# Moving the value projection to another place among the slots of a batch in a fused attention layer

## What was changed

Only the slots of some side jobs change. The value projection of the next batch (two parts, each three matmuls of TensorE, then a copy by ACT) goes from slots 44 and 46 to slots 20 and 22. The turns of the embedding, the six parts of the narrowing (the second feed-forward matmul) and the mean, square and variance of the statistics go one slot later, the square and the variance keeping their distances from the mean.

```diff
 AT_EMB = (34, 35)
-AT_EMB_TURN = (36, 37)
-AT_FC2 = (38, 39, 40, 41, 42, 43)
-AT_V = (44, 46)
+AT_EMB_TURN = (37, 38)
+AT_FC2 = (39, 40, 41, 42, 43, 44)
+AT_V = (20, 22)
 AT_NORM_TURN = (46, 47)
 ...
-AT_MEAN, AT_SQUARE, AT_VAR = 38, 40, 41
+AT_MEAN, AT_SQUARE, AT_VAR = 39, 41, 42
```

## The program it belongs to

```python
h = concatenate([patches(x) @ w_tok.T + b_tok, table[x_txt]], axis=1)        # 8 x 708 x 128
qkv = (layernorm(h) @ Wqkv).reshape(B, N, 3, HEADS, HEAD_DIM)                # v: the value projection
content = einsum('bhnd,bhmd->bhnm', q + u_bias, k)
pos_score = relative_shift(einsum('bhnd,mhd->bhnm', q + v_bias, pe @ Wpos))
attn = softmax((pos_score + content) * HEAD_DIM ** -0.5)
h = h + einsum('bhnm,bhmd->bhnd', attn, v).reshape(B, N, C) @ Wproj + bproj
ll, lh, hl, hh = haar_dwt2(layernorm(h))                                     # feed-forward on ll
ll_new = gelu(interp(ll) @ fc1_w.T + fc1_b) @ fc2_w.T + fc2_b
h = h + haar_idwt2(ll_new, lh, hl, hh)
```

## Baseline

| what | value |
|---|---|
| time, median of 3 runs | 985.36 us (983.16 to 998.33) |
| the profiled execution: time, span | 988.92 us, 987.0 us |
| busy share: PE, PE weight load | 88%, 56% |
| busy share: DVE, ACT, GpSimd (POOL) | 73%, 70%, 26% |
| chain that ended last, by engine | PE 57%, DMA 14%, DVE 12%, ACT 7%, issue 7% |
| bytes moved by DMA | 292.48 MB, mean 296 GB/s |

### One profiled run, no edit

How to read it: one execution, slowest core, us unless ns; L and a number is a source line. 1 busy time by engine, 2 the same in 40 slices (tenths; PEclk the granted TensorE clock), 3 DMA queues, 4 the chain that set the end, 5 groups by cost and what they waited for, 6 DMA issues and landing times.

```text
span 987.0 us, 20513 instructions
## 1 busy us (share of the span) xinstructions
PE 866.8 (88%) x7026; PEld 551.7 (56%) x7026; DVE 724.9 (73%) x1395; ACT 690.5 (70%) x992; POOL 259.2 (26%) x207
## 2 busy tenths in 40 slices
PE   3559999999989899999999899999989989999854
PEld 2315555665656566665666556565656656565533
DVE  4227778878777978878777978787777976788651
ACT  2457777877868787877878687776867786776521
POOL 6524012512143212612124212522130310101012
PEclk9669999999989999999999999998989998999995
DMA  4599999999899989999899989999799998999300
GB/s 129 145 347 361 349 363 308 355 352 338 259 357 331 346 291 300 361 350 339 253 358 356 313 304 296 339 357 317 260 336 310 348 317 247 358 362 315 97 16 15
DMA packets 130429, 292.48 MB, mean 296 GB/s; under 512 B 15754, under 2 KB 35832, under 8 KB 130352
## 3 DMA queue, kind: packets, MB, share of 16 engines
q1 hardware_dynamic: 73776, 150.72, 47.1%
q10 hardware_dynamic: 49152, 130.70, 37.6%
q0 software_dynamic: 7424, 9.97, 3.4%
HBM read 139.12 MB, written 133.58 MB: 276 GB/s over the span
## 4 chain that ended last, share of the span: by engine, by line
PE 57%; DMA 14%; DVE 12%; ACT 7%; issue 7%; POOL 1%; ACTq 1%; SPq 0%; DVEq 0%; POOLq 0%
PE ps_turn L730 17%; DMA s_shifted<-scratch_raw 13%; PE ps_out L745 10%; PE ps_key L718 10%; PE ps_pos L706 8%; DVE s_shifted L1205 8%; PE ps_side L682 2%; PE ps_side L635 2%; ACT s_raw L936 2%; PE ps_side L692 2%; DVE s_shifted L1209 1%; PE ps_side L642 1%; ACT s_probs_t L956 1%; ACT s_hidden L927 1%; ACT L927 1%
## 5 line engine op out<-in xcount | busy, mean ns | idle before, releaser
L1205 DVE CUSTOM_DVE_ANT_0 s_shifted<-ps_key,s_shifted 128x708 f32<-128x708 f32 (+1 forms) x384 | 342.7, 892 | 158.6 <-PE ps_key L718 128.9
L956 ACT ACTIVATE s_probs_t<-ps_turn 118x768 f32<-118x768 f32 (+1 forms) x384 | 292.0, 760 | 116.3 <-PE ps_turn L730 107.6
L936 ACT ACTIVATE s_raw<-ps_pos 128x708 f32<-128x708 f32 (+1 forms) x375 | 285.7, 762 | 76.5 <-PE ps_pos L706 69.7
L730 PE MATMUL ps_turn<-s_ident,s_shifted 128*118 128x128 f32 (+1 forms) x2304 | 308.6, 271 | 12.9 <-ACT s_probs_t L956 10.3
L730 PEld LDWEIGHTS ps_turn<-s_ident,s_shifted 128*118 128x118 f32 (+1 forms) x2304 | 263.2, 140 | 57.2 <-issue 23.2
L1209 DVE TENSOR_SCALAR s_shifted<-s_shifted,s_top 128x708 f32<-128x708 f32 (+1 forms) x384 | 267.3, 696 | 13.7
L718 PE MATMUL ps_key<-s_k_pack,s_q_pack 96*128 96x354 bf16 (+1 forms) x768 | 186.1, 324 | 29.5 <-DVE s_top L1205 28.6
L706 PE MATMUL ps_pos<-s_pos_pack,s_q_pack 99*128 99x354 bf16 (+1 forms) x750 | 184.1, 328 | 20.6 <-ACT s_raw L936 15.6
L745 PE MATMUL ps_out<-s_probs_t,s_v_ones 118*32 118x256 f32 (+1 forms) x2304 | 176.7, 381 | 0.6 <-ACT s_probs_t L956 0.6
L718 PEld LDWEIGHTS ps_key<-s_k_pack,s_q_pack 96*128 96x128 bf16 (+1 forms) x768 | 70.5, 102 | 95.8 <-DVE s_top L1205 53.4
L706 PEld LDWEIGHTS ps_pos<-s_pos_pack,s_q_pack 99*128 99x128 bf16 (+1 forms) x750 | 60.5, 104 | 102.8 <-issue 61.4
(11 more groups left out here) (157 smaller groups left out, 673.4 us busy)
## 6 DMA issues: line engine op xcount, KB each, us to landing
scratch_raw<-s_raw ACTq DMA_DIRECT2D x160, 709.0 KB, 7.6
s_shifted<-scratch_raw SPq DMA_DIRECT2D x80, 1416.0 KB, 10.7
scratch_raw<-s_raw ACTq DMA_DIRECT2D x32, 443.1 KB
s_shifted<-scratch_raw SPq DMA_DIRECT2D x16, 885.0 KB
s_k_pack<-s_parts SPq DMA_DIRECT2D x96, 88.5 KB, 7.2
s_patches<-patches POOLq DMA_DIRECT2D x8, 588.0 KB
s_q_pack<-s_parts SPq DMA_DIRECT2D x96, 48.0 KB, 5.0
s_q_pack<-s_parts SPq DMA_DIRECT2D x96, 40.5 KB, 7.9
```

The lines of the kernel that those rows point to most:

```text
L730: last = pe.transpose(tiles3(ps_turn, ROWS)[0:TP, j // 3, j % 3, 0:rows], shifted[n // GROUP % SHIFT_RING][0:rows, hh, j * TP:(j + 1) * TP ...
L936: act.activation(raw[w % RAW_RING][0:rows, hh, 1:SEQ + 1].rearrange("p (a n) -> p a n", a=2), bank[0:rows, :, 0:HALF], ACT.Copy).then_inc( ...
L956: act.activation(probs_t[m % 2][0:TP, hh, :, at:at + rows].rearrange("p (a b) n -> p a b n", a=2), tiles3(ps_turn, ROWS)[0:TP, :, :, 0:row ...
L1205: dve.tensor_tensor_reduce(out=both, in0=ps_key[0:rows, :, 0:HALF], in1=both, scale=1.0, scalar=-3.0e38, op0=ALU.add, op1=ALU.max, accum_o ...
```

## On the chip

Faster: a run takes 0.66% less time than it did.

| | before | after |
|---|---|---|
| time, median of 18 runs each | 986.57 us | 978.67 us |
| range | 980.11 to 998.33 us | 976.25 to 982.14 us |
| ratio of the times | | 0.9934, 95% interval 0.9915 to 0.9954 |
| the profiled execution: time, span | 988.92 us, 987.0 us | 976.25 us, 974.3 us |

The ratio is a gain of 0.66%, 6.5 us of 986.57 us. In a second set, on one chip with other kernels, the same change measured 0.9900 (0.9864 to 0.9937). The ratios leave out executions more than 1.5% above the fastest of the same kernel, so that they can differ from what the medians give (here 7.9 us less). The profiled executions lie 12.7 us apart: that of before took 2.4 us more than the median of its runs, and that of after is the fastest of its own. So the traces are read for where time lies, not for the size of the gain.

What follows compares the result with a forecast made beforehand. TensorE sets the pace in most slots, shared with a bank wait and shifted-tile loads. Per batch 1.7 us off the end less 0.9 us leaves 0.8, 5.6 us in seven; counting some 4 us gives 981 us, between 974 and 989.

Steps and rivals of the forecast that it cites:

- The end of the batch: Slots 44 to 46: 2.29 us of projections and bank wait leave, 0.56 us of narrowing comes, some 1.7 us shorter.
- The middle: Slots 20 and 22: 1.72 us of matmuls added, about half hides in TensorE's idle time, 0.9 us lands on the path.
- ACT's copies fit in its idle time: Slots 20 and 22: ACT's copies of the moved projection fit in its idle time; no size given.
- The turns and the statistics change little: The turns and statistics move by one slot and should change little; no size given.
- The full DMA engines: Loads ending at slot 16 run on full DMA engines, so of 5.6 us only some 4 us are counted on.
- The strongest way to the other side: DMA alone times slot 16's tile: 1.7 us returns as waiting, 0.9 us stays, about 992 us; chance of slower 0.02.

## Review

### Why the prediction was right, and where its terms were off

**The main cause.** The forecast was 981 us, from 985.36 us, and the kernel took 978.67 us (median, from 986.57 us; ratio 0.9934, 6.5 us). TensorE's work of the value projection was moved from a place where it cost its full time and a wait to places where part of it hides. At slot 46 the second part shared the one side bank with a turn: 0.86 us of matmuls and 0.57 us of wait for ACT's copy. Without it, slot 46 takes 1.99 us instead of 3.48 us. The end of the batch (slots 36 to 47) fell from 29.73 to 27.77 us, the middle (slots 20 to 23) rose from 7.93 to 8.87 us; the difference, 1.02 us, is 7.1 us in seven batches.

That the places set the price is shown by kernels in which parts of the change, or other places, were tried. The table sets seven times the change of these slots beside the measured time, both against before:

| what moved | by the slots | measured, 95% interval |
|---|---|---|
| the whole change, two sets | -7.1 us | -6.5 us (-8.4 to -4.5), -9.9 us (-13.5 to -6.2) |
| the whole change without the later turns | -8.2 us | -11.7 us (-15.7 to -7.6) |
| the projection alone to slots 20 and 22, two sets | -4.5 us | -0.4 us (-4.5 to 3.8), -1.8 us (-5.4 to 1.8) |
| the projection alone to slots 22 and 44 | -10.6 us | -7.8 us (-11.5 to -4.1) |
| its second part alone to slot 45 | -5.3 us | -2.1 us (-5.2 to 1.2) |
| narrowing, turns and statistics one slot later, alone | +1.6 us | +2.2 us (-1.2 to 5.5) |

The sharpest pair was measured on one chip: with the projection at slots 22 and 44 instead of 20 and 22, and nothing else changed, the slots take 0.86 us less, 6.0 us in seven batches, and the median fell by 6.8 us (988.75 to 981.96 us).

The Trainium skill, "Perfetto Trace Analysis", section "Matmuls", says that independent groups of matmuls should rotate through PSUM banks so that ACT's or DVE's copy of one overlaps the next group's matmuls. The trace agrees: with all side jobs in one bank, the turn waited up to 0.6 us for ACT's copy of the projection in six batches of the stretch read, and in none once the job before it stood two slots earlier. No run here gave a side job a second bank.

**The end of the batch.** Predicted was 1.7 us less, from 2.29 us that leave and 0.56 us of narrowing that comes. Measured was 1.96 us, but both terms were mis-sized, and that the sum came near is luck: one gain was put 0.71 us too high and the other 0.94 us too low, which nearly cancels. The first part of the projection was worth 0.08 us at slot 44, not 0.86: DVE was late there with the result, and TensorE worked in its shadow. With the projection moved alone, the end gave 1.58 us (29.73 to 28.15). And the narrowing part in slot 44 was counted as an addition, though all six parts only went one slot later; the later slots took another 0.38 us off, of which 0.35 us show at slot 45 (1.94 to 1.59 us). Why that slot gets shorter is not shown.

**The middle.** Predicted: half of 1.72 us hides, 0.9 us stays. Measured: 0.94 us, again for another reason than the one given. The idle time of the stretch did not take half of each part: with a part at slot 22 and the other at 44, slots 20 to 23 stayed at 7.93 us, so slot 22 is free, where DVE has a job of 0.94 us of its own. The 0.94 us are those of the part at slot 20 and what follows it, more than its 0.86 us. That ACT's copies fit in its idle time failed at slot 20: ACT waits there 0.60 us for the projection, and copy (0.49 us) and squares (0.84 us) then stand ahead of its next copy of position scores, on which the chain runs on; slot 21 takes 2.13 us instead of 1.94.

**"The turns and the statistics change little".** For the turns this held: with them put back the kernel took 0.9882 of the time of before, no more than with them moved (0.9900). For the statistics it is open, since no run moves them without the narrowing. What failed is that the later slots and the projection's move were priced one by one. The later slots alone gave 1.0022, the projection alone 0.9996 and 0.9982, and both together 0.9934 and 0.9900: in this change the gain is that of the pair. If the projection stays at slot 44, it meets the last narrowing part and its bank there: slots 36 to 43 fall by 1.84 us, but slots 44 to 47 take 11.17 us instead of 9.09.

**The full DMA engines.** Predicted: they eat some 1.6 of 5.6 us. In the whole change nothing of the sort is seen: 7.1 us less in the slots, 6.5 us less in time, and slots 0 to 15, where the gain was to be lost, took 35.74 us on average, before 36.02. With the projection moved alone, however, slots 0 to 15 got longer by 0.6 to 0.8 us on average of five batches (by 0.2 to 0.3 us with the five that begin one later), and DVE's waits for shifted tiles rose from 11.2 us to 27.6 and 25.0 us. It is not the amount that had to be moved: with the load of the patches, 588 KB, taken out of that stretch, the time stayed at 1.0006 of before. Holding back GpSimd's loads at the start of the batch, as the later result does in the whole change, brought slots 0 to 15 back to 35.76 us and the time to 0.9969, with an interval from 0.9934 to 1.0004.

**The strongest way to the other side**, that the end's gain comes back as a longer wait for tiles while the middle still pays, did not happen to the whole change, but the projection alone came near to it: 0.64 us less in the slots, 4.5 us in seven batches, and no gain measured.

**The clock.** In its trace, TensorE ran before the change at half its clock (1.2 GHz) for 3 to 7 us at five of seven starts of a batch, after it at none, and at three with the turns put back, though that kernel was as fast. Nor does a higher mean clock alone make the gain: over the executions of one chip it was 0.939 before, and 0.947 both with the projection at slots 20 and 22 (0.9996) and with it at 22 and 44 (0.9921). But the clock is not cleared. Within one kernel the longer executions are those at the lower clock: before, on one chip, 978.9 to 980.5 us at 0.948 to 0.953, and 988.0 to 993.3 us at 0.934 to 0.940. That spread is as large as the gain; whether the clock lengthens those executions, or the waits that lengthen them let the clock fall, no run tells.

The Trainium skill, "TensorE: Matmul & The Clock Gate", section "HAM oscillation — how this bites in real kernels", tells of a kernel whose clock falls back each time TensorE waits long for a DMA. The traces agree in part: waits of TensorE stand ahead of a fall here too, but short ones, for ACT's copies, and they do not decide. With the turns put back, 2.09 us busy of 3.00 us, the longest wait 0.72 us, went ahead of a fall, and in the whole change the same 2.09 us of 3.00 us, the longest wait 0.73 us, ahead of none.

**What stays open.** Why the projection alone gains less than its slots say, and why the whole lay 8.1 us ahead of it on one chip (0.9900 against 0.9982), of which the slots explain 2.7 us. The intervals, some 3.6 us each way, leave room for much of that gap; but all measurements that left the narrowing where it was fell short of their slots, by 1.4 to 5.1 us. Late tiles are one place where it shows, but the total of DVE's waits for them does not rank the kernels: it was 28.2 us with the parts at slots 22 and 44, which gained 7.8 us, and 19.2 us with the patches loaded later, which gained nothing. That the start of GpSimd's loads makes the tiles late is supported by one trace, not shown by the time.

### What to carry to other kernels

Price a side job by the slot that it leaves and the slot that it enters, not by its length: the same three matmuls of 0.86 us cost 0.08 us at slot 44 and nothing at slot 22, where DVE had a long job of its own, but 0.74 us at slot 45, 0.94 us at slot 20, and 1.49 us at slot 46 with the wait for the bank. Moved to the two cheap slots, 22 and 44, with nothing else changed, the projection gained 0.8%. When a change moves a job and makes room for it, time the two halves apart as well: here neither gained alone, and the pair gained 0.7% to 1.0%.

### What the runs showed of the hardware

A full DMA share says little of the rate: in slots 46 to 47 of the whole change it was 1.05 at 354 GB/s, and at the start of the next batch 1.03 at 411 GB/s (first row below). Equal idle time of TensorE in 3 us went ahead of a fall of the clock in one kernel (a mean of 0.63 in the next 3 us, with the turns put back) and of none in the whole change, below; in these traces a fall at the start of a batch cannot be read from that idle time alone.

The idle time named for the whole change is in this row (busy time by stretch):

```profile
504.00:507.00 3.00, 2.09 (x20) 1.36 (x18) 2.28 (x4) 2.97 (x6) 0.00 (x0) 1.00 1.03 411
507.00:510.00 3.00, 2.93 (x27) 1.98 (x26) 2.87 (x6) 2.33 (x3) 2.28 (x2) 1.00 1.05 405
```
